# State mask on VectorE, fourth keys moved up in a step, idle products in the prologue, last places behind two tiles' inputs

## The diff under test

Five edits. `masked_state` runs on VectorE, after `residual(t - 1)` and before `gate_cols(t + 1)`, in place of GpSimd. In TensorE's step `values(t, 2)` stands before `qkv(t + 1, 0)`, and `qkv(t + 1, 3)` before `turn_heads(t - 1, 1)` and `head(t, 5)`; the ring has k3 and v3 before y1 accordingly. In the prologue three products of the up-weights with themselves, into a bank that nobody reads, stand before the first up-product, and four after the second. VectorE's `places_out(7)` comes after the inputs of the first two expert tiles. GpSimd's scatter of the last second choices comes before the fourth and the sixth send, two batch rows each, in place of all four before the third.

```diff
@@ -82,8 +82,8 @@
     KV = ["k0", "v0", "k1", "v1", "k2", "v2", "k3", "v3"]
     STEP = [("score", -3), ("st0", 0), ("st1", 0), ("hnT", -2),
             ("st2", 0), ("st3", 0), ("k0", 1), ("v0", 1), ("count", -4), ("y0", -1),
-            ("k1", 1), ("v1", 1), ("k2", 1), ("v2", 1), ("y1", -1),
-            ("k3", 1), ("v3", 1), ("gateT", 1), ("q0", 1), ("q1", 1),
+            ("k1", 1), ("v1", 1), ("k2", 1), ("v2", 1), ("k3", 1), ("v3", 1), ("y1", -1),
+            ("gateT", 1), ("q0", 1), ("q1", 1),
             ("xm0", 3), ("down0", -1), ("down1", -1), ("tT", -3), ("xm1", 3), ("uq0", 1), ("uq1", 1), ("gtok", 1),
             ("z0", 0), ("z1", 0), ("fc", -2), ("logit", -3)]
 
@@ -1035,11 +1035,19 @@
                                       start=(f == 0), stop=(f == 1))
                     last.then_inc(written, 1)
 
+            def warm_up(bank, n):
+
+                for _ in range(n):
+                    mm(bank[:, :], wupT[:, 0, :], wupT[:, :, :].rearrange("p o c -> p (o c)"), start=True, stop=True)
+
+            taken(pe, None, "wup")
+            warm_up(pA[1], 3)
             pe.wait_ge(sem("xn_ready"), B)
             pe.wait_ge(sem("tables_made"), 1)
             pe.wait_ge(sem("pool_tables_made"), 1)
             up(0, 0, ("xm0", "xm1"))
             up(1, 0, ("xm0", "xm1"))
+            warm_up(pA[1], 4)
             for b in range(B):
                 qkv(0, b)
             gate_rows(0)
@@ -1073,9 +1081,10 @@
                 if nxt:
                     state(t, 2)
                     state(t, 3)
+                if now:
+                    values(t, 2)
+                if nxt:
                     qkv(t + 1, 0)
-                if now:
-                    values(t, 2)
                 if four:
                     counts(t - 4)
                 if one:
@@ -1087,12 +1096,13 @@
                     qkv(t + 1, 2)
                 if now:
                     values(t, 3)
+                if nxt:
+                    qkv(t + 1, 3)
                 if one:
                     turn_heads(t - 1, 1)
                 if now:
                     head(t, 5)
                 if nxt:
-                    qkv(t + 1, 3)
                     gate_rows(t + 1)
                 if now:
                     from_state(t, 1)
@@ -1392,6 +1402,13 @@
                                            bank[:, f * HPH * DE:(f + 1) * HPH * DE], ALU.mult, ALU.add
                                            ).then_inc(*((read, 1) if f else (sem("state_part"), 1)))
 
+            def masked_state(t):
+                taken(dve, t, "st3")
+                dve.wait_ge(sem("state_used"), 2 * t + 2)
+                v.tensor_tensor(KVm[:, :, :], KV[:, :, :],
+                                bc(headmask[:, :, :].rearrange("p h d -> p (h d)"), 1, HALVES * B),
+                                ALU.mult).then_inc(sem("state_ready"), 1)
+
             def norm_a(t, f):
 
                 o = osb[:, f]
@@ -1658,6 +1675,7 @@
                 if one:
                     residual(t - 1)
                 if nxt:
+                    masked_state(t)
                     gate_cols(t + 1)
                 if t + 2 < T:
                     conv(t + 2, 1)
@@ -1782,7 +1800,6 @@
             places(7)
             taken(dve, T - 1, "count")
             v.tensor_copy(tailrow[:, :], offs[0:1, :]).then_inc(sem("tails_known"), 1)
-            places_out(7)
 
             def inputs(r, u, e):
 
@@ -1847,6 +1864,7 @@
             dve.wait_ge(sem("b2_loaded"), 16)
             for u in range(2):
                 inputs(0, u, dve.value_load(packs0[0:1, 2 * ROUNDS + u:2 * ROUNDS + u + 1], min_val=0, max_val=E - 1))
+            places_out(7)
             round_(0, True)
             with dve.Fori(1, ROUNDS - 1) as r:
                 round_(r, True)
@@ -1963,23 +1981,16 @@
                     g.tensor_scalar(sx[:, f], xact2[t % 2][:, f], vecs[:, 2, f:f + 1], 0.0, ALU.mult, ALU.add
                                     ).then_inc(sem("sx_ready" if f else "waits_apart"), 1)
 
-            def masked_state(t):
-                taken(pool, t, "st3")
-                pool.wait_ge(sem("state_used"), 2 * t + 2)
-                g.tensor_tensor(KVm[:, :, :], KV[:, :, :],
-                                bc(headmask[:, :, :].rearrange("p h d -> p (h d)"), 1, HALVES * B),
-                                ALU.mult).then_inc(sem("state_ready"), 1)
-
             def rsqrt(ap, n, ready, count, done):
                 pool.wait_ge(sem(ready), count)
                 g.tensor_tensor(ap, ap, mhalf[:, 0:n], ALU.pow).then_inc(sem(done), 1)
 
-            def scatter(s, choices):
+            def scatter(s, choices, batches=range(B)):
                 pool.wait_ge(sem("slots_ready"), s + 1)
                 pool.wait_ge(sem("row_part"), 2 * (s + 1))
                 pool.wait_ge(sem("rows_scaled_out"), B * (s + 1))
                 for k in choices:
-                    for b in range(B):
+                    for b in batches:
                         g.indirect_dma_start(
                             xs, bass.IndirectOffsetOnAxis(slots[side(s)][:, k, b:b + 1].bitcast(U32), 0),
                             xrows[side(s)][:, b, k, :], None
@@ -2006,8 +2017,6 @@
                     scatter(t - 4, (0,))
                 if three:
                     row_scale(t - 3)
-                if nxt:
-                    masked_state(t)
                 if four:
                     scatter(t - 4, (1,))
                 if now:
@@ -2044,8 +2053,12 @@
                     ).then_inc(sem(f"y_sent{u}"), 16)
 
             for u in range(UNROLL):
-                if u % 2 == 0 and u < 4:
-                    scatter(7, (u // 2,))
+                if u == 0:
+                    scatter(7, (0,))
+                if u == 3:
+                    scatter(7, (1,), (0, 1))
+                if u == 5:
+                    scatter(7, (1,), (2, 3))
                 send(0, u)
             with pool.Fori(1, ROUNDS) as r:
                 for u in range(UNROLL):
```

More of the change, by code:

```diff
@@ L1075, in step @@
                     state(t, 3)
-                    qkv(t + 1, 0)
                 if now:
                     values(t, 2)
+                if nxt:
+                    qkv(t + 1, 0)
                 if four:
```

## The computation

```python
x = x + _L0_conv_ref(_gn(x), ...)              # mLSTM: up, conv of 4 taps, silu, q k v, gates, decayed attention
t = _to_tokens(x)
t = t + _L1_attn_ref(_ln_t(t), fc_w, fc_b, score_w)   # causal softmax pooling over the first axis (4)
t = t + _L1_ffn_ref(_ln_t(t), Wr, br, ln_g, ln_b, W1, b1, W2, b2)

# inside the mLSTM, for each head
D = jnp.exp(logD - m)                          # logD: cumulative log forget gates plus input gate, causal
Cmat = jnp.einsum('bhid,bhjd->bhij', qh, kh) * D
h_cell = jnp.einsum('bhij,bhjd->bhid', Cmat / (norm + EPS), vh)

# inside the expert layer
top_p, top_idx = jax.lax.top_k(softmax(xt @ Wr + br), 2)
h = gelu(xe @ W1[e] + b1[e]);  y = h @ W2[e] + b2[e]
out = (weights[:, :, None] * sel).sum(axis=1)
```

## The kernel as it stood

| | before |
|---|---|
| median of 3 runs | 635.29 us (633.16 to 639.2) |
| the profiled execution | 635.23 us |
| span of its profile | 633.4 us |
| TensorE (PE) busy | 522.9 us, 83% |
| VectorE (DVE) busy | 460.5 us, 73% |
| ScalarE (ACT) busy | 366.4 us, 58% |
| GpSimd (POOL) busy | 281.5 us, 44% |
| mean granted TensorE clock | 0.915 of full |

### Profiler output for the unedited kernel

How to read it: one execution, slowest core, us unless ns; L and a number is a source line. 1 busy time by engine, 2 the same in 40 slices (tenths; PEclk the granted TensorE clock), 3 DMA queues, 4 the chain that set the end, 5 groups by cost and what they waited for, 6 DMA issues and landing times.

```text
span 633.4 us, 12714 instructions
## 1 busy us (share of the span) xinstructions
PE 522.9 (83%) x3370; PEld 407.3 (64%) x3371; DVE 460.5 (73%) x1467; ACT 366.4 (58%) x924; POOL 281.5 (44%) x289
## 2 busy tenths in 40 slices
PE   6468999999998989989889987544689999999940
PEld 4434766667667667567566655343488999999940
DVE  7735667776778869979968786788775667776726
ACT  4266768676576785775766864534354555555520
POOL 7721025223251253653554727655764444444530
PEclk9579999999999999999999999665698999999985
DMA  6000000000000000000000502300332222222219
GB/s 168 34 2 0 1 0 1 2 1 0 1 2 1 1 1 10 26 1 19 18 1 18 151 0 56 120 26 26 81 91 61 67 60 63 64 63 69 67 61 343
DMA packets 34574, 28.08 MB, mean 44 GB/s; under 512 B 6823, under 2 KB 30265, under 8 KB 34528
## 3 DMA queue, kind: packets, MB, share of 16 engines
q1 hardware_dynamic: 24288, 16.45, 9.5%
q0 software_dynamic: 4352, 8.47, 3.7%
q10 hardware_dynamic: 5888, 2.62, 1.4%
HBM read 16.36 MB, written 11.67 MB: 44 GB/s over the span
## 4 chain that ended last, share of the span: by engine, by line
PE 43%; DVE 23%; issue 9%; ACT 9%; DMA 8%; POOL 4%; DVEq 2%; SPq 1%; POOLq 0%; ACTq 0%
PE pO L1199 5%; PE pO L955 4%; PE pS L936 4%; DVE x_tok L1487 3%; PE pS L1186 3%; ACT w L566 3%; PE pA L1186 2%; PE pG L897 2%; PE pG L867 2%; PE pO L945 2%; DMA expert_out<-yT,vext 2%; DVE cacc L1323 2%; DVE PT L1382 2%; DMA vext<-expert_rows 2%; DMA ktok<-expert_out 2%
## 5 line engine op out<-in xcount | busy, mean ns | idle before, releaser
L955 PEld LDWEIGHTS pO<-vext,PT 128*128 128x128 f32 x512 | 63.5, 192 | 25.7 <-DVE PT L1382 19.0
L955 PE MATMUL pO<-vext,PT 128*128 128x33 f32 x512 | 64.4, 271 | 9.1 <-DVE PT L1382 9.1
L936 PE MATMUL pS<-w,xact 128*128 128x512 f32 x128 | 65.3, 591 | 0.0
L790 ACT ACTIVATE sz<-pA,b1f 128x128 f32<-128x128 f32 x144 | 41.3, 368 | 41.3 <-PE pA L1186 41.3
L1975 POOL TENSOR_TENSOR var<-var,mhalf 128x16 f32<-128x16 f32 x16 | 49.2, 3074 | 29.0 <-DVE var L1414 29.0
L1975 POOL TENSOR_TENSOR rs<-rs,mhalf 128x4 f32<-128x4 f32 x16 | 16.3, 1021 | 102.6 <-DVE rs L1500 53.6
L790 ACT ACTIVATE sx<-pS,b1f 128x128 f32<-128x128 f32 x144 | 41.2, 367 | 33.4 <-PE pS L1186 31.2
L1983 POOL DMA_INDIRECT expert_rows<-xrow,slot x48 | 49.1, 1022 | 25.1 <-issue 11.8
L591 ACT ACTIVATE D<-pA 128x512 f32<-128x512 f32 x64 | 38.1, 595 | 33.8 <-PE pA L931 33.4
L2041 POOL DMA_INDIRECT expert_out<-yT,vext x36 | 35.4, 982 | 47.1 <-DVE yT L1812 45.9
L1382 DVE TENSOR_TENSOR PT<-pS,D 128x512 f32<-128x512 f32 x64 | 44.0, 688 | 9.3 <-ACT D L591 7.1
(11 more groups left out here) (348 smaller groups left out, 1392.9 us busy)
## 6 DMA issues: line engine op xcount, KB each, us to landing
vs<-expert_rows SPq DMA_DIRECT2D x36, 65.0 KB
vext<-expert_rows SPq DMA_DIRECT2D x36, 65.0 KB, 1.8
x_tok<-in_x SPq DMA_DIRECT2D x8, 256.0 KB, 6.3
w<-in_L_ffn_W SPq DMA_DIRECT2D x8, 256.0 KB, 4.8
w<-in_L_ffn_W SPq DMA_DIRECT2D x1, 2048.0 KB, 10.3
xT<-expert_out SPq DMA_DIRECT2D x4, 512.0 KB, 4.9
out<-x_tok ACTq DMA_DIRECT2D x8, 256.0 KB, 6.7
expert_rows<-xrow,slot POOLq DMA_INDIRECT x48, 2.5
```

What stands on the lines that cost most here:

```text
L790: nc.scalar.activation(hidT[u % 2][:, k, :], bank[:, ROWS * (k % 2):ROWS * (k % 2 + 1)], ACT.Gelu, bias=b1f[:, u % WBUFS, k:k + 1]).then_i ...
L936: mm(pS[n % 2][:, :], xact2[t % 2][:, f, b, :], qbd2[t % 2][:, f, b].rearrange("p h i -> p (h i)"), start=True, stop=True).then_inc(sem("s ...
L955: last = mm(pO[b // 2][:, o:o + DE], PT[:, n % 2, h, :], vext2[t % 2][:, b, HPH * f + h, :], start=False, stop=True, skip_group_check=True)
```

## Timing with the edit

Slower: a run takes 0.61% more time than it did.

The changed kernel takes 641.12 us (median of 29 runs, 637.42 to 643.89), the kernel before on the same chips 637.62 us (29 runs, 633.16 to 640.04). The ratio is 1.0061, interval 1.0046 to 1.0077: the change costs 3.9 us, between 2.9 and 4.9. I had forecast 2.5 us less than before. The profiled execution of after took 641.64 us with a span of 639.8 us, against 635.23 and 633.4 us before. These two executions lie 6.4 us apart, more than the medians, so the two traces overstate the loss.

The account below looks back on a forecast made before the run. The prediction took a chain of waits that changes engines as the bound, with TensorE about nine tenths busy. Order minus 2, mask plus 2, prologue zero and entry minus 2.5 gave 632.8 us, between 626.5 and 638.5.

Parts of the forecast that it names:

- The order of the step: TensorE's step: gate rows wait less for ScalarE's copy, second head turn waits for fourth keys' copy; 0.3 us a step, 2 less.
- the copy can come earlier: Step, gate rows: with fourth keys' and values' products moved up, ScalarE's copy of the fourth values comes earlier.
- The prologue: Prologue: three idle products lose about 2.2 us, four later ones give about 2 us back by keeping the clock up; zero.
- The mask: State mask on VectorE: about 1.15 us, idle time covering all but perhaps 0.3 us a step; plus 2 in the sum.
- The mask takes 2.4 us of GpSimd, on which nobody waits: Each step, kernel before: the state mask occupies GpSimd for 2.4 us and holds up no other engine.
- The entry: Experts' entry: last places, 2.1 us, leave the first tile's front, a load comes 3 us earlier, later sends wait; minus 2.5.
- The strongest way to the other side: VectorE has no slack at the mask, 1.15 us on the chain in seven steps, 2.2 us lost in prologue: 642 us.

## Looking back

### Why the prediction was wrong

I forecast 2.5 us less; it became 3.9 us more (ratio 1.0061, 1.0046 to 1.0077). The main cause is a pair of losses of about equal size, each shown by making that part alone: the new order of TensorE's step costs 4.7 us (ratio 1.0074, 1.0039 to 1.0109), and the idle products of the prologue cost 4.0 us (1.0062, 1.0032 to 1.0092). The cause of the first, shown by moving one copy on ScalarE, is that the copy of the fourth keys did not move along with the product. Changing the entry to the experts alone took 1.8 us off and moving the mask alone 1.9 us, both with intervals that just reach zero. The four parts add up to plus 5.0 us, within the spread of the 3.9.

**The order of the step: forecast 2 us less, measured 4.7 us more.** The step that failed was that with the fourth keys' and values' products moved up "the copy can come earlier", and that the new wait of the second head turn for this copy would leave a gain of 0.3 us a step. I took the reader of a bank to follow its writer. But the copy has its own place in ScalarE's program: from step 4 on it stands behind the scaled rows (1.71 us), two copies of the output and the squares. In step 5 it started 3.0 us after the last of the third values' copies before (292.28 to 295.28 us) and 2.9 us after it with the change (298.84 to 301.76 us), so an earlier product brought no earlier copy. The ring (the fixed order in which small products take two banks) meanwhile made the second head turn wait for the bank of these keys. A wait of 0.64 us at the gate rows, which stood late in the half step, became one of 1.85 us ahead of the head turn and of the next scores, in each of steps 4 to 6 (0.71 us in steps 1 to 3, without scaled rows). With the same order and ScalarE's copy moved ahead of that work, no such wait is left in steps 0 to 6 and the kernel takes 630.8 us against 636.88 us, ratio 0.9914 (0.9882 to 0.9947). The same edit of TensorE is worth plus 4.7 or minus 5.5 us by the place of one copy on another engine. With the order alone the first halves of steps 4 to 6 grew by 1.1 to 1.3 us, one of them by 1.6 us more, and that of step 0 shrank by 0.6 us: about 3 us of the 4.7 without the 1.6. The 1.6 us are a stretch at half clock that began right behind one of the waits of 1.86 us; in the trace of the whole change one began right behind the wait of 1.82 us. Over the runs with the order alone the mean granted clock was 0.905 in the median, before 0.909. How much of the rest is clock is not shown.

**The prologue: forecast zero, measured 4.0 us more.** The mechanism of the first three idle products was right, its size too small: I had put the first up-product 4 us later and the loss, after its gain from full clock, at 2.2 us. They take 5.35 us at half clock, in a place where TensorE had only 0.47 us to wait, so the up-product starts 4.9 us later; it takes 2.0 us less (1.73 for 3.71), and the chain loses 2.9 us up to the second key product. The step that failed is the other: the four idle products behind the up-products were to keep the clock up over the key and value products and give about 2 us back. In the changed kernel the granted clock was 1.00 from 37 to 43 us and 0.50 from 46 to 49 us, after TensorE had been busy only 1.25 us of the 3 us from 43 to 46, waiting for ScalarE; the key and value products took 6.3 us up to the gate rows (46.80 to 53.12) where they had taken 5.8 (44.79 to 50.61). In the run with all seven idle products and nothing else the clock fell later, after 48 us, and the stretch still took 5.8 us. The Trainium skill, TensorE: Matmul & The Clock Gate, says under "What's actually happening" that activity lifts the gate and idleness closes it again, between the two levels 1.2 and 2.4 GHz; this trace agrees, with 1.00 and 0.50, and shows the limit of the remedy: idle products cannot fill the waits that come after them. With all seven alone the trace shows 2.9 us of the measured 4.0 (2.0 to 5.9) up to the first state product. With the four later products alone the kernel takes 634.21 us against 636.88 us, ratio 0.9968 (0.9939 to 0.9998): the first three carry the loss.

**The mask: forecast 2 us more, measured 1.9 us less (4.0 less to 0.2 more).** Its length on VectorE was right in kind, 1.25 us against my 1.15. The step that failed was "The mask takes 2.4 us of GpSimd, on which nobody waits", which I had read from semaphores: they do not show that on GpSimd the mask blocked VectorE. In each of the seven steps of the kernel before, a small VectorE instruction that takes 0.27 or 0.47 us lasted 2.5 to 3.5 us and ended with the mask. Together they were 16.8 us too long, and the seven masks on VectorE take 8.8 us; with the mask moved alone VectorE is busy 451.8 us in place of 460.5 us, 8.7 us less. Little of it reaches the path. I had counted on idle time before the exponentials at 307.5 us to cover the mask; in that step it was 0.14 us. With the mask moved alone it stands on the chain in step 5 with 1.28 us, but VectorE is no longer 1.0 us late at the exponentials before it, and GpSimd's product sx, moved earlier by the same edit, no longer runs beside the convolution. The half steps that hold the mask kept their length to within 0.6 us, apart from one in which the kernel before had a stretch at half clock. Whether the mask alone gains anything is not settled.

**The entry: forecast 2.5 us less, measured 1.8 us less (3.7 less to 0.2 more).** Mechanism right, size too large, and the send that had stood behind four scatters was the third, not the second. With this part alone the first tile's products start 2.3 us earlier after the last counts (3.2 us instead of 5.5), as forecast for the last places that left their front. But the turn of the second round's third tile, the one that had waited for a load and was to come 3 us earlier, comes 1.9 us earlier (24.5 us after the counts instead of 26.4 us), and the opening of the third round 2.2 us earlier. Two further scatters now stand before the fourth send, as forecast, and the loads of the second round also stand behind nine stores of SyncE's queue, which begin only when the first eight loads are out; I had not counted these.

**The strongest way to the other side** was named with the wrong cause: I had 642 us for a mask that lies on the chain in full in every step and 2.2 us lost in the prologue (those terms add up to 641 us). The time came near it (641.1 us), but by luck: it got there through the order and the prologue. What stays open: the trace of after has five stretches at half clock between 188 and 400 us, four of some 3 us and one of 7 us; before has one there. The idle products alone have two and the order alone four, but the mask alone and the entry alone, which lost nothing, have three each (one of them 10 us long). Such a stretch costs about 1.7 us (the first half of step 3 took 24.89 us with one and 23.21 us without), so part of the 6.4 us between the two profiled executions is of this kind. Against their being the cause of the 3.9 us speaks the mean granted clock of whole runs: it is 0.909 in the median for after and for before.

### What to carry to other kernels

When a product is moved ahead, move its reader on the other engine as well: look up what stands before that copy in the reader's program, and which product claims the same bank next. Products that are only there to warm TensorE belong where its next instruction is known to wait longer than they take; three at half clock took 5.35 us in a gap of 0.47 us. Before calling an instruction on GpSimd free because nobody waits for it, compare the durations of VectorE's instructions that overlap it with those of the same instructions elsewhere.

### What the runs showed of the hardware that was not expected

The state mask on GpSimd, which reads and writes SBUF, held up VectorE without any semaphore. Kernel before, VectorE (steps 1 and 4) and then GpSimd (step 4; the mask of step 1 ran from 121.49 to 123.91 us):

```profile
121.71 2.48 DVE L1340 TENSOR_TENSOR_SCAN lc<-fmin,lcar,fabs 32x128 f32<-32x128 f32 x1 [0.27 <-ACT fabs L550]
...
254.65 3.28 DVE L1351 TENSOR_TENSOR fmin<-lc,g 32x128 f32<-32x128 f32 x1
```
```profile
255.38 2.40 POOL L1969 TENSOR_TENSOR KVm<-KV,headmask 128x1056 f32<-128x1056 f32 x1
```

An instruction of 0.27 us elsewhere lasted 3.28 us and ended at 257.93 us, the mask at 257.78 us. It happened in all seven steps: to two plain operations on two SBUF inputs (3.28 and 2.91 us) and to five scans, which also have two (2.48 us in steps 0 to 3 and 3.54 us at 347.17 us, otherwise 0.47). In steps 4 to 6 the held instruction starts 0.3 to 0.9 us before the mask's recorded start; why, these rows do not show. The Trainium skill, SBUF — State Buffer, under "Who interferes with whom", says that a VectorE instruction with two SBUF inputs contends with a GpSimd instruction that reads SBUF, for a pair of ports that one of them holds exclusively; these rows agree. GpSimd's product sx of 128 x 512 elements cost VectorE less: beside it the three parts of the convolution took 2.95 us in place of 2.33.

The same mask of 128 x 1056 elements took 2.42 us on GpSimd and 1.25 us on VectorE. And TensorE's granted clock falls to one half for some 3 us even where it is busy nine tenths of the time (36.5 of the 40 us from 170 to 210 us, kernel after), after waits of 0.9 to 1.8 us: there a wait of 1.23 us up to 190.81 us, then products at half clock from 192 to 195 us.
